# A vision tower on eight cores: one barrier instead of two ahead of its Mamba block, and a re-ordered start and first direction of the scan

## The chip, the cores and the metric

The kernel runs on the 8 cores of one Trainium2 chip. Every core takes 8 of the 64 images and runs the same program on them; the cores exchange nothing. The metric is the device time in microseconds (us) of the slowest core.

## The reference, cut to what matters

A tokenizer (a 4x4 convolution, a deformable convolution with bilinear sampling, two batch norms and leaky ReLUs) makes 36 tokens of 192 features per image. Four residual blocks follow: Mamba in both directions, a routed attention with a feed-forward net, rotary attention, and a mixture of 8 experts. The change touches the seam between tokenizer and Mamba, and Mamba itself:

```python
h = tok(x, ...)
h = h + attn(layernorm(h), ...)            # the Mamba block
# inside: h' = LN(h); fwd = mamba(h'); bwd = flip(mamba(flip(h'))); out = h' + 0.5 * (fwd + bwd)
xz = h @ in_w.T;  u, z = split(xz)
u = silu(conv_b + causal depthwise conv of u over 4 taps)
dt, B, C = split(u @ xproj_w.T)
delta = softplus(dt @ dt_w.T + dt_b);  A = -exp(A_log)
# for every token t, 384 channels, 16 states s:
hst = exp(delta_t * A) * hst + (delta_t * u_t) * B_t
y_t = sum_s(hst * C_t)
y = (y + u * D) * silu(z);  return y @ out_w.T
```

## The kernel before

Five engines run their own instruction streams and meet at semaphores. In this kernel every stream is written out by hand, so the order in the code is the order on the engine: `pe` is the matrix engine (TensorE, PE), `act` ScalarE, `dve` VectorE, `pool` GpSimd, `sp` the queue that issues all DMAs.

A core's 8 x 36 = 288 tokens are the free axis; the 384 inner channels of Mamba are three blocks of 128 partitions (k = 0, 1, 2). The recurrence over tokens is one scan instruction of VectorE over 3 x 288 = 864 elements. There are 32 such **units** n: 16 states in the forward direction (n = 0 to 15), then 16 in the backward one. In unit n

- ScalarE computes the decays exp(delta * A) with three activations into a PSUM tile `mb_hs` (`decays`, L1179), of which there are two, so it runs at most two units ahead;
- GpSimd multiplies `du` = delta * u by the row B_n (`mb_bu`, L1248), in a ring of four;
- VectorE scans (L1297). In 22 of the units (**own**) it then also multiplies by the row C_n (`times_c`, L1305). In the other 10 (n = 1, 4, 7, ..., 28, **pooled**) it scans into `mb_kept`, and GpSimd multiplies by C_n (L1234) after having made B-products three units further;
- PE adds the product to the sum in PSUM (`total`, `total_pooled`, L1066); VectorE may be two products ahead of it;
- the rows B_n and C_n are written to `bc_scratch` once per direction (`store`, L963) and are then loaded, spread over 128 partitions, 144 KB each, into rings of eight (L971, L979). Weights of later stages are loaded between them on the same queue (L992).

Since a scan runs over 8 images and 3 blocks at once, it has to start anew at every image: there delta gets 1e30 added (`FAR`, `starts_far`, L1273), so that the decay is 0.

**The head** of Mamba, from `xproj(0)` to the first scan: PE's product, ScalarE's copy `rows(0)` (L1142), a load of the activation table for Exp and Ln (L1189), exp of A_log (L1190), three `absolute`, `exponential`, `logarithm` (L1146, L1150, L1154), VectorE's `softplus` (L1262), `times_u` (L1267) and `starts_far` (L1273) for the three blocks, GpSimd's first product in three parts (L1240), ScalarE's first decays. `copy_gates` (L1133) frees the PSUM that PE needs for `other_conv` (L1004), the backward direction's convolution.

**The backward direction is prepared inside the forward scan**, at unit numbers written in the loops: on ScalarE `copy_conv` (L1137), the `Silu` of u between two table loads (L1213, L1214), `rows(1)` (L1142), `other_parts` and `other_softplus` (L1158 to L1164); on PE `xproj(1)` (L1013), `dt_(1)` (L1030), `skips(1)` (L1060); on VectorE `dt_rows(1)` (L1258) and `other_steps` (L1277 to L1283). On SP `store(1)` stands ahead of the load of B_16.

Between stages stands `give_back`: a barrier of all engines, a clear of the stage's semaphores by GpSimd, and a second barrier (L161 to L163). `layer_norm` opens Mamba and, later, the routed block; with `twice` it also makes `mr` (L748), which only ScalarE's x1 (L778) needs. `warm_up` is a run of products that nobody reads.

## Time and profile before

| | |
|---|---|
| median of 3 runs | 341.11 us (340.86 to 341.36) |
| the profiled execution | 339.61 us |
| its span on the slowest core (core 5) | 338.3 us |
| spans of the eight cores | 334.5 to 338.3 us |
| busy: PE, VectorE, ScalarE, GpSimd | 283.3, 232.7, 158.2, 108.0 us |
| tokenizer; Mamba; the three later blocks (rounded) | 0 to 84; 84 to 207; 207 to 338 us |

The span is the time from the first to the last instruction on a core; what lies around it is the 1.3 us to the execution's own time. Times in the rows are us from the span's start. A row of the timeline gives start, duration, engine, line, operation, output<-inputs and, in brackets, how long the engine was idle before it and who ended that wait.

### The profile page before, as it was taken

The numbers are of one execution on the slowest core, as the hardware profiler recorded it, in microseconds if no ns is written. First come the engines' busy times: TensorE is split into PE (matmuls) and PEld (weight loads), VectorE is DVE, ScalarE is ACT, GpSimd is POOL, SyncE is SP. The second block draws the span as 40 slices with busy tenths as digits, with TensorE's granted clock in tenths as the row PEclk, the third lists the DMA queues.
The fourth block names the chain that finished last, engine by engine and source line by source line (L and its number), as shares of the span: only waits on it lengthen the run. The fifth ranks groups of instructions, "written<-read, shape, count | busy, mean of one in ns | idle before, by whom it ended". The sixth has DMA issues, their size and how long they took to land. (4 is left out here: it accounts for less than half of the span.)

```text
span 338.3 us, 4992 instructions; the slowest of 8 cores (334.5 to 338.3 us)
## 1 busy us (share of the span) xinstructions
PE 283.3 (84%) x1824; PEld 201.0 (59%) x1824; DVE 232.7 (69%) x401; ACT 158.2 (47%) x317; POOL 108.0 (32%) x80
## 2 busy tenths in 40 slices
PE   8897699796896959895665587997999889899997
PEld 7466578595764724452222246676878468677665
DVE  0969996971447876999999984292635585559651
ACT  2879965500465673744544442632253244443210
POOL 1000000000207985979999902530120370000000
PEclk9979979799996996787999999996999999999999
DMA  6866930000005993689798000000000000000000
GB/s 140 200 140 164 226 92 29 28 15 0 2 15 120 275 245 45 128 170 170 142 221 184 1 0 0 2 21 10 0 3 0 0 16 14 2 1 2 0 0 26
DMA packets 19367, 24.11 MB, mean 71 GB/s; under 512 B 6567, under 2 KB 16062, under 8 KB 19216
## 3 DMA queue, kind: packets, MB, share of 16 engines
q1 hardware_dynamic: 19344, 23.81, 31.7%
q8 instruction: 14, 0.23, 0.3%
q14 instruction: 9, 0.07, 0.1%
HBM read 23.00 MB, written 0.33 MB: 69 GB/s over the span
## 5 line engine op out<-in xcount | busy, mean ns | idle before, releaser
L1248 POOL TENSOR_TENSOR mb_bu<-mb_du,mb_b_row 128x864 f32<-128x864 f32 x31 | 61.5, 2011 | 1.9 <-DVE mb_du L1280 1.9
L1066 PE MATMUL mb_ps_y<-mb_prod,ident 128*128 128x512 f32 (+1 forms) x88 | 42.3, 611 | 22.7 <-DVE mb_prod L1305 22.7
L1297 DVE TENSOR_TENSOR_SCAN mb_hs<-mb_hs,mb_bu 128x864 f32<-128x864 f32 x22 | 42.9, 1949 | 3.2 <-ACT mb_hs L1179 3.1
L1066 PEld LDWEIGHTS mb_ps_y<-mb_prod,ident 128*128 128x128 f32 x88 | 16.8, 208 | 46.3 <-DVE mb_prod L1305 32.9
L431 PE MATMUL tok_ring<-tok_wts,tok_stem_pt 120*32 120x432 f32 (+1 forms) x240 | 37.4, 584 | 2.3 <-DVE tok_wts L667 2.3
L432 PE MATMUL tok_ring<-tok_wts,tok_stem_pt 120*32 120x144 f32 (+1 forms) x240 | 35.3, 307 | 0.0
L1179 ACT ACTIVATE mb_hs<-mb_free,mb_a_neg 128x288 f32<-128x288 f32 x48 | 20.1, 472 | 21.7 <-DVE mb_prod L1305 18.6
L432 PEld LDWEIGHTS tok_ring<-tok_wts,tok_stem_pt 120*32 120x32 f32 (+1 forms) x240 | 28.0, 118 | 3.5
L798 POOL TENSOR_TENSOR R<-R,mb_x 96x576 f32<-96x576 f32 x1 | 1.4, 1401 | 88.3 <-ACT mb_x L778 88.3
L1179 ACT ACTIVATE mb_hs<-mb_delta,mb_a_neg 128x288 f32<-128x288 f32 x48 | 21.5, 491 | 12.5 <-DVE mb_prod L1305 5.9
L667 DVE TENSOR_TENSOR tok_wts<-tok_wts,tok_coords_b 120x2880 f32<-120x2880 f32 (+3 forms) x12 | 25.9, 2158 | 0.4
L2101 PE MATMUL exp_ps<-ahead_eln_feat,w_exp_w 96*128 96x288 f32 x96 | 24.7, 411 | 0.2 <-DVE exp_hh L2252 0.2
L542 ACT ACTIVATE tok_wts<-tok_coords_b,tok_pix_xy 120x576 f32<-120x576 f32 x35 | 24.7, 769 | 0.0
L1305 DVE TENSOR_TENSOR mb_prod<-mb_hs,mb_c_row 128x864 f32<-128x864 f32 x22 | 23.3, 1057 | 0.8
L1234 POOL TENSOR_TENSOR mb_prod_p<-mb_kept,mb_c_row 128x864 f32<-128x864 f32 x10 | 20.1, 2006 | 5.2 <-DVE mb_kept L1297 5.1
L2101 PEld LDWEIGHTS exp_ps<-ahead_eln_feat,w_exp_w 96*128 96x128 f32 x96 | 17.8, 190 | 6.4 <-issue 1.2
L1297 DVE TENSOR_TENSOR_SCAN mb_kept<-mb_hs,mb_bu 128x864 f32<-128x864 f32 x10 | 19.5, 1947 | 1.8 <-ACT mb_hs L1179 1.8
L431 PEld LDWEIGHTS tok_ring<-tok_wts,tok_stem_pt 120*32 120x32 f32 (+1 forms) x240 | 16.0, 114 | 3.1 <-DVE tok_wts L667 3.1
L663 DVE TENSOR_SCALAR tok_wts<-tok_wts 120x2880 f32<-120x2880 f32 (+3 forms) x12 | 13.8, 1154 | 3.5 <-ACT tok_wts L542 3.5
L1066 PE MATMUL mb_ps_y<-mb_prod_p,ident 128*128 128x512 f32 (+1 forms) x40 | 16.1, 526 | 0.0
L2180 ACT ACTIVATE exp_h<-exp_ps,w_exp_b 128x288 f32<-128x288 f32 (+1 forms) x14 | 6.2, 497 | 16.9 <-PE exp_ps L2101 16.9
L549 ACT ACTIVATE tok_sampled<-tok_ring 128x432 f32<-128x432 f32 x8 | 4.2, 524 | 19.6 <-PE tok_ring L432 19.6
(409 smaller groups left out, 582.5 us busy)
## 6 DMA issues: line engine op xcount, KB each, us to landing
mb_c_row<-bc_scratch SPq DMA_DIRECT2D x31, 144.0 KB, 8.6
mb_b_row<-bc_scratch SPq DMA_DIRECT2D x30, 144.0 KB, 7.6
tok_coords_b<-offset_scratch SPq DMA_DIRECT2D x7, 540.0 KB, 8.0
w_exp_w<-in_e_w SPq DMA_DIRECT2D x6, 384.0 KB
tok_w_dcn<-in_dcn_w SPq DMA_DIRECT2D x1, 1152.0 KB, 8.1
w_mlp_w<-in_ffn_w SPq DMA_DIRECT2D x2, 576.0 KB
tok_patches<-in_patches SPq DMA_DIRECT2D x6, 168.0 KB, 4.2
w_inp_w<-in_in_w SPq DMA_DIRECT2D x1, 576.0 KB
```

The lines of the kernel that those rows point to most:

```text
L431: pe.matmul(out[c * QUAD:(c + 1) * QUAD, 0:MAIN], lhs, w[0:rows, k, 0:MAIN], start=k == 0, stop=k == KT - 1)
L432: last = pe.matmul(out[CHUNKS * QUAD:P, c * REST:(c + 1) * REST], lhs, w[0:rows, k, MAIN:SMP], start=False, stop=k == KT - 1 and c == CHUN ...
L542: last = act.activation(y.rearrange("p (h s) -> p h s", h=2) if n == 0 else y, src, ACT.Abs, bias=pix_xy[:, 1 + k:2 + k])
L663: dve.tensor_scalar(y[:, a:b, :], y[:, a:b, :], 1.0, 1.0, ALU.min, ALU.subtract).then_inc(haty_done, 1)
L667: dve.tensor_tensor(w, w, coords_b[:, n, 1, :].unsqueeze(1).to_broadcast([PT, b - a, SMP]), ALU.mult).then_inc(wts_done, 1)
L1066: last = pe.matmul(ps_y[:, at_cols], ident[:], flat(x)[:, at_cols], start=n == 0, stop=n == UNITS - 1)
L1179: last = act.activation(hs[n % HS_RING][:, k * TOK:(k + 1) * TOK], (delta, delta1)[d][:, k, :], ACT.Exp, scale=a_neg[:, k, s:s + 1])
L1234: pool.tensor_tensor(prod_p[i % 2][:], kept[i % 2][:], c_row[n % ROW_RING][:].unsqueeze(1).to_broadcast([P, DT, TOK]), ALU.mult).then_inc( ...
L1248: pool.tensor_tensor(bu[n % RING][:], du[d][:], b_row[n % ROW_RING][:].unsqueeze(1).to_broadcast([P, DT, TOK]), ALU.mult).then_inc(bu_done, 1)
L1297: dve.tensor_tensor_scan(o, a, x, 0.0, ALU.mult, ALU.add).then_inc(scan_done, 1)
L1305: dve.tensor_tensor(prod[i % 2][:], hs[n % HS_RING][:, 0:YCOLS].rearrange("p (k t) -> p k t", t=TOK), c_row[n % ROW_RING][:].unsqueeze(1). ...
L2101: last = pe.matmul(bank[g][0:rows(q), 0:TOK], lhs, featT[:, h, :], start=h == 0, stop=h == 1)
```

## The change

It has nine parts.

1. The tokenizer ends with one barrier and no clear. Its semaphores (`m.taken`) go to `mamba`, whose `give_back` clears both sets.
2. Three filler products on PE ahead of that barrier.
3. `layer_norm` makes its three normalized tiles first and `mr` behind them (Mamba's and the routed block's).
4. The Exp/Ln table is loaded ahead of `rows(0)`; `exponential` and `logarithm` of a block come earlier in the order of the nine activations.
5. `starts_far` of the forward direction goes from VectorE to ScalarE, as an Identity with a bias of 1e30 held in a new tile `mb_far` that GpSimd sets. `softplus` and `times_u` now alternate without anything between them.
6. `copy_gates` stands behind unit 0's decays instead of inside them.
7. `copy_conv` 0, 1, 2 behind decays 1, 2, 3 (before: 1, 2, 2), the `Silu` behind decays 6 (before 3), `rows(1)` behind 9 (7), `other_parts` behind 11 (10), `other_softplus` behind 12 (11).
8. PE: `xproj(1)` behind the total of unit 6 (5), `dt_(1)` behind 8 (7), `skips(1)` behind 11 (9).
9. VectorE: `dt_rows(1)` behind unit 8 (6), `other_steps` behind 13 (12).

```diff
@@ tokenizer, PE
             for t in range(done, TILES):
                 deformed(t)
+            warm_up(pe, ps_off, ident, 3)
@@ tokenizer, its end
-        m.give_back()
+        nc.all_engine_barrier()
+    return m.taken
@@ layer_norm, VectorE
+            for t in range(TILES):
+                dve.tensor_scalar(x[:, t, :], ...).then_inc(normed, 1)
             if twice:
                 dve.scalar_tensor_tensor(out=mr[:], ...).then_inc(mr_done, 1)
-            for t in range(TILES):
-                dve.tensor_scalar(x[:, t, :], ...).then_inc(normed, 1)
@@ mamba
-        m = Mem(nc, ctx, "mb")
+        m = Mem(nc, ctx, "mb", taken)
+        far = m.sb("far", [P, 1])
@@ PE, in the loop over the units
-                if n == 5:
+                if n == 6:
                     xproj(1)
-                if n == 7:
+                if n == 8:
                     dt_(1)
-                if n == 9:
+                if n == 11:
                     skips(1)
@@ ScalarE
+            def starts_far(k):
+                act.wait_ge(du_done, k + 1)
+                starts = delta[:, k, 0:TOK:POS]
+                act.activation(starts, starts, ACT.Identity, bias=far[:]).then_inc(far_added, 1)
...
                 for k in range(DT):
+                    if n == 0:
+                        starts_far(k)
                     if d == 0:
-                        act.wait_ge(delta_done, min(k + 1 + (n == 0), DT))
-                    if n == 0 and k == 1:
-                        copy_gates()
+                        act.wait_ge(far_added, k + 1)
...
+            act.preload_act_table_set(EXP_LN)
             rows(0)
-            act.preload_act_table_set(EXP_LN)
@@ VectorE
-            softplus(0)
-            times_u(0)
-            softplus(1)
-            starts_far(0)
-            times_u(1)
-            softplus(2)
-            starts_far(1)
-            times_u(2)
-            starts_far(2)
+            for k in range(DT):
+                softplus(k)
+                times_u(k)
...
-                if n == 6:
+                if n == 8:
                     dt_rows(1)
-                if n == 12:
+                if n == 13:
                     other_steps()
```

ScalarE from the last forward `Silu` (L1129) to the decays of unit 1, before. `mb_delta<-mb_hs` is `absolute`, `mb_delta<-mb_delta` is `exponential` or `logarithm`, `mb_hs<-mb_delta,mb_a_neg` are decays, three to a unit.

```order
L1129 ACTIVATE mb_u<-mb_hs,w_scn_cols 128x288
L1142 ACTIVATE mb_dbl<-mb_hs 32x288
L1189 ACT_TABLE_LOAD
L1190 ACTIVATE w_scn_a_log<-w_scn_a_log 128x48
...
L1154 ACTIVATE mb_delta<-mb_delta 128x288 x2
L1179 ACTIVATE mb_hs<-mb_delta,mb_a_neg 128x288
L1133 ACTIVATE mb_z_gate<-mb_free 128x864
L1179 ACTIVATE mb_hs<-mb_delta,mb_a_neg 128x288 x5
```

The same place after the change (its line numbers are a few higher):

```order
L1132 ACTIVATE mb_u<-mb_hs,w_scn_cols 128x288
L1197 ACT_TABLE_LOAD
L1145 ACTIVATE mb_dbl<-mb_hs 32x288
L1199 ACTIVATE w_scn_a_log<-w_scn_a_log 128x48
...
L1157 ACTIVATE mb_delta<-mb_delta 128x288
L1163 ACTIVATE mb_delta<-mb_delta,mb_far 128x8
L1188 ACTIVATE mb_hs<-mb_delta,mb_a_neg 128x288
L1163 ACTIVATE mb_delta<-mb_delta,mb_far 128x8
L1188 ACTIVATE mb_hs<-mb_delta,mb_a_neg 128x288
L1163 ACTIVATE mb_delta<-mb_delta,mb_far 128x8
L1188 ACTIVATE mb_hs<-mb_delta,mb_a_neg 128x288
L1136 ACTIVATE mb_z_gate<-mb_free 128x864
```

The table load now comes ahead of the copy of the rows, three small activations stand between the decays of unit 0, and the gates' copy has moved behind them.

ScalarE from the decays of unit 1 to `rows(1)`, before (the first row holds two of unit 0 and three of unit 1):

```order
L1179 ACTIVATE mb_hs<-mb_delta,mb_a_neg 128x288 x5
L1137 ACTIVATE mb_u<-mb_free,w_scn_cols 128x288
L1179 ACTIVATE mb_hs<-mb_delta,mb_a_neg 128x288 x3
L1137 ACTIVATE mb_u<-mb_free,w_scn_cols 128x288 x2
L1179 ACTIVATE mb_hs<-mb_delta,mb_a_neg 128x288 x3
L1213 ACT_TABLE_LOAD
L1213 ACTIVATE mb_u<-mb_u 128x864
L1214 ACT_TABLE_LOAD
L1179 ACTIVATE mb_hs<-mb_delta,mb_a_neg 128x288 x12
L1142 ACTIVATE mb_dbl<-mb_free 32x288
```

And after:

```order
L1188 ACTIVATE mb_hs<-mb_delta,mb_a_neg 128x288 x3
L1140 ACTIVATE mb_u<-mb_free,w_scn_cols 128x288
L1188 ACTIVATE mb_hs<-mb_delta,mb_a_neg 128x288 x3
L1140 ACTIVATE mb_u<-mb_free,w_scn_cols 128x288
L1188 ACTIVATE mb_hs<-mb_delta,mb_a_neg 128x288 x3
L1140 ACTIVATE mb_u<-mb_free,w_scn_cols 128x288
L1188 ACTIVATE mb_hs<-mb_delta,mb_a_neg 128x288 x9
L1222 ACT_TABLE_LOAD
L1222 ACTIVATE mb_u<-mb_u 128x864
L1223 ACT_TABLE_LOAD
L1188 ACTIVATE mb_hs<-mb_delta,mb_a_neg 128x288 x9
L1145 ACTIVATE mb_dbl<-mb_free 32x288
```

The third `copy_conv` and the block of two table loads and the `Silu` have moved behind the decays of units 3 and 6, and `rows(1)` behind those of unit 9.

VectorE around `dt_rows(1)` (the `COPY`), before; a scan is listed as `SCALAR_TENSOR_TENSOR` into `mb_hs` or `mb_kept`:

```order
L1297 SCALAR_TENSOR_TENSOR mb_kept<-mb_hs,mb_bu 128x864
L1297 SCALAR_TENSOR_TENSOR mb_hs<-mb_hs,mb_bu 128x864
L1305 TENSOR_TENSOR mb_prod<-mb_hs,mb_c_row 128x864
L1297 SCALAR_TENSOR_TENSOR mb_hs<-mb_hs,mb_bu 128x864
L1305 TENSOR_TENSOR mb_prod<-mb_hs,mb_c_row 128x864
L1258 COPY mb_dbl<-mb_free 12x288
```

After, it stands two units further on:

```order
L1301 SCALAR_TENSOR_TENSOR mb_kept<-mb_hs,mb_bu 128x864
L1301 SCALAR_TENSOR_TENSOR mb_hs<-mb_hs,mb_bu 128x864
L1309 TENSOR_TENSOR mb_prod<-mb_hs,mb_c_row 128x864
L1268 COPY mb_dbl<-mb_free 12x288
```

Before, the copy followed unit 6 (the third unit of the piece shown); now it follows unit 8, and units 7 and 8 are done ahead of it.

## Rows read from the trace of the kernel before

**Rows 1.** Window: stretch, length, busy PE, PEld, VectorE, ScalarE, GpSimd (instructions), clock, DMA share, GB/s.

```profile
158.50:189.60 31.10, 20.03 (x49) 8.66 (x48) 30.82 (x21) 15.10 (x36) 31.10 (x17) 0.99 0.79 159
```

**Rows 2.** Timeline of VectorE: units 3, 4, 5 and `dt_rows(1)`.

```profile
116.62 1.97 DVE L1297 TENSOR_TENSOR_SCAN mb_hs<-mb_hs,mb_bu 128x864 f32<-128x864 f32 x1 [1.28 <-ACT mb_hs L1179]
...
121.52 1.96 DVE L1297 TENSOR_TENSOR_SCAN mb_kept<-mb_hs,mb_bu 128x864 f32<-128x864 f32 x1 [1.84 <-ACT mb_hs L1179]
123.39 1.94 DVE L1297 TENSOR_TENSOR_SCAN mb_hs<-mb_hs,mb_bu 128x864 f32<-128x864 f32 x1
...
132.53 0.45 DVE L1258 COPY mb_dbl<-mb_free 12x288 f32<-12x288 f32 x1 [3.15 <-PE mb_free L1013]
```

**Rows 3.** Barriers and clears by line: ns min/median/max, first and last start.

```profile
L161 DVEq EVENT_SEMAPHORE  x2: 21/21/21, 83.9 to 206.1; - x2
...
L162 POOLq EVENT_SEMAPHORE_RANGE_CLEAR  x2: 308/350/391, 84.1 to 206.3; - x2
...
L163 DVEq EVENT_SEMAPHORE  x2: 21/21/21, 84.6 to 206.9; - x2
```

**Rows 4.** Timeline at the seam: PE's first products behind it, `mr`, the normalized tiles.

```profile
84.75 2.83 PE L140 MATMUL mln_ps_t<-ident 128*96 128x128 f32 x24 [2.22 <-PEq L163]
...
86.61 0.16 DVE L748 SCALAR_TENSOR_TENSOR mln_mr<-mln_mv,mln_r 96x3 f32<-96x3 f32 x1
86.69 0.95 DVE L751 TENSOR_SCALAR mln_x<-R,mln_mv,mln_r 96x192 f32<-96x192 f32 x3
```

**Rows 5.** Timeline of ScalarE, the head: `rows(0)`, the table, `logarithm(0)`.

```profile
97.69 0.40 ACT L1142 ACTIVATE mb_dbl<-mb_hs 32x288 f32<-32x288 f32 x1 [1.10 <-PE mb_hs L1013]
98.11 1.28 ACT L1189 ACT_TABLE_LOAD   x1
...
101.22 0.45 ACT L1154 ACTIVATE mb_delta<-mb_delta 128x288 f32<-128x288 f32 x1
```

**Rows 6.** Timeline, the head's end: GpSimd's first product, the first scan.

```profile
102.80 0.79 POOL L1240 TENSOR_TENSOR mb_bu<-mb_du,mb_b_row 128x288 f32<-128x288 f32 x1 [10.63 <-DVE mb_du L1267]
...
107.22 1.97 DVE L1297 TENSOR_TENSOR_SCAN mb_hs<-mb_hs,mb_bu 128x864 f32<-128x864 f32 x1 [1.77 <-ACT mb_hs L1179]
```

**Rows 7.** `starts_far` by line: ns min/median/max, first and last start.

```profile
L1273 DVE TENSOR_SCALAR mb_delta<-mb_delta x3: 175/608/679, 102.9 to 105.3; 128x8 f32<-128x8 f32 x3
```

**Rows 8.** Timeline, rotary attention: VectorE's product of two SBUF tiles beside GpSimd.

```profile
275.08 1.41 POOL L2039 TENSOR_TENSOR R<-R,w_prj_b 96x576 f32<-96x576 f32 x1
...
275.42 1.53 DVE L1424 TENSOR_TENSOR aat_kb<-rot_k,w_msk_k 96x432 f32<-96x432 f32 x1
```

**Rows 9.** Timeline: `other_conv` on PE, `copy_conv(0)` on ScalarE.

```profile
106.43 8.38 PE L1004 MATMUL mb_free<-mb_u_pre,diag_taps 128*128 128x288 f32 x24 [3.11 <-ACT mb_z_gate L1133]
...
110.51 0.50 ACT L1137 ACTIVATE mb_u<-mb_free,w_scn_cols 128x288 f32<-128x288 f32 x1 [2.05 <-PE mb_free L1004]
```

**Rows 10.** Window ahead of `other_conv`; columns as in Rows 1.

```profile
105.00:106.00 1.00, 0.00 (x0) 0.00 (x0) 0.42 (x2) 1.00 (x2) 0.68 (x1) 0.50 0.28 103
```

**Rows 11.** Core 2, timeline of PE: `other_conv`.

```profile
107.69 5.63 PE L1004 MATMUL mb_free<-mb_u_pre,diag_taps 128*128 128x288 f32 x23 [3.10 <-ACT mb_z_gate L1133]
```

**Rows 12.** Timeline of PE, core 5: total of unit 5, `xproj(1)`.

```profile
126.48 3.25 PE L1066 MATMUL mb_ps_y<-mb_prod,ident 128*128 128x512 f32 x4 [3.58 <-DVE mb_prod L1305]
129.66 2.84 PE L1013 MATMUL mb_free<-mb_u,w_scn_w_x 128*64 128x288 f32 x6
```

**Rows 13.** Timeline of GpSimd: two of its C-products, three B-products between them.

```profile
184.28 2.00 POOL L1234 TENSOR_TENSOR mb_prod_p<-mb_kept,mb_c_row 128x864 f32<-128x864 f32 x1
...
192.16 2.00 POOL L1234 TENSOR_TENSOR mb_prod_p<-mb_kept,mb_c_row 128x864 f32<-128x864 f32 x1
```

**Rows 14.** Timeline: issue of the load of C_27, and the product that uses it.

```profile
171.23 0.43 SPq L979 DMA_DIRECT2D mb_c_row<-bc_scratch  x1
...
188.64 1.06 DVE L1305 TENSOR_TENSOR mb_prod<-mb_hs,mb_c_row 128x864 f32<-128x864 f32 x1
```

**Rows 15.** That load in the list of issues: last number, us to landing.

```profile
mb_c_row<-bc_scratch SPq DMA_DIRECT2D x1, 144.0 KB, 12.7
```

More of the change, by code:

```diff
@@ L1187, in _ @@
                 silu(k)
+            act.preload_act_table_set(EXP_LN)
             rows(0)
-            act.preload_act_table_set(EXP_LN)
             act.activation(a_log[:], a_log[:], ACT.Exp).then_inc(a_exp, 1)
             absolute(0)
+            exponential(0)
             absolute(1)
-            exponential(0)
+            logarithm(0)
+            exponential(1)
             absolute(2)
-            exponential(1)
-            logarithm(0)
+            logarithm(1)
             exponential(2)
-            logarithm(1)
             logarithm(2)
             act.wait_ge(a_done, 1)
+            act.wait_ge(far_set, 1)
             for n in range(UNITS):
@@ L1204, in _ @@
                 decays(n)
-                if n == 1:
-                    copy_conv(0)
-                if n == 2:
-                    copy_conv(1)
-                    copy_conv(2)
-                if n == 3:
+                if n == 0:
+                    copy_gates()
+                if 1 <= n <= DT:
+                    copy_conv(n - 1)
+                if n == 6:
                     act.wait_ge(item_copied, 1 + DT)
@@ L1214, in _ @@
                     act.preload_act_table_set(EXP_LN)
-                if n == 7:
+                if n == 9:
                     rows(1)
-                if n == 10:
+                if n == 11:
                     other_parts()
-                if n == 11:
+                if n == 12:
                     other_softplus()
@@ L1267, in times_u @@
                 dve.tensor_tensor(du[0][:, k, :], delta[:, k, :], u[0][:, k, :], ALU.mult).then_inc(du_done, 1)
-            def starts_far(k):
-                dve.wait_ge(du_done, k + 1)
-                starts = delta[:, k, 0:TOK:POS]
-                dve.tensor_scalar(starts, starts, FAR, None, ALU.add).then_inc(delta_done, 1)
             def other_steps():
@@ L2315, in tower @@
         diags = Diagonals(nc, ctx)
-        tokenizer(nc, A, R, ident, offD, early, weights["scn"], diags)
+        taken = tokenizer(nc, A, R, ident, offD, early, weights["scn"], diags)
         late, more = late_weights(nc, ctx, A)
         weights.update(more)
-        mamba(nc, weights, R, ident, bcD, late, diags)
+        mamba(nc, weights, R, ident, bcD, late, diags, taken)
         vals = Values(nc, ctx)
```

11 lines of the change are left out of this document (6 added, 5 removed).

## The prediction

> **What bounds the kernel now.** I read the spans of the cores first: 334.5 to 338.3 us, the same program on each, so what differs is each core's clock, and the slowest one counts. Then the windows of Mamba. In a steady stretch of four periods (a period is two own units and a pooled one) VectorE is busy 30.82 of 31.10 us and GpSimd 31.10 of 31.10 [rows 1]. A period is 31.10 / 4 = 7.78 us. A pooled unit takes 123.39 - 121.52 = 1.87 us of VectorE [rows 2], so an own one takes (7.78 - 1.87) / 2 = 2.96. No wait is left there, and the change does not touch this stretch. Its target is what lies ahead of it. The waits of VectorE between first and last unit show three: 1.28 us before the scan of unit 3, 1.84 before unit 4, both ended by ScalarE, and 3.15 before `dt_rows(1)`, ended by PE's `xproj(1)` [rows 2], together 6.27 us. Mamba's scans are one serial chain on VectorE, and the blocks behind Mamba need its result, so what VectorE saves here the end saves.
>
> **The change part by part.** All on core 5.
>
> *Barrier.* VectorE leaves the first barrier at 83.9 and the second at 84.6 [rows 3]: the second and the clear cost **0.7**. The clear of 0.31 us is not dropped but moves to Mamba's end, where the clear of 0.39 stands already; the code clears two separate ranges there, so **+0.33** with the gap. The fillers: 12 products take 2.83 us [rows 4], three take 0.7, inside the 2.22 us in which PE stood idle before the seam [rows 4], and VectorE's last token work is done later than they are. Cost 0; without that cover it would be 0.7.
>
> *Layer norm.* `mr` stands 86.69 - 86.61 = 0.08 us ahead of the tiles [rows 4]. Behind them it is needed only by x1, which ScalarE makes after its half of `featT`. **-0.08** in Mamba, -0.08 again in the routed block.
>
> *Head.* On the clock of before, `xproj(0)` is there at 97.69; the first scan starts at 107.22 [rows 5, 6]. The load of 1.28 us ran from 98.11, on the chain [rows 5]; now it begins when the last `Silu` is done (96.59, that is 97.69 less the idle 1.10) and ends at 97.88, so `rows(0)` comes 0.2 later and the chain behind it 1.1 earlier. `logarithm(0)` has three activations ahead of it instead of five, of 0.33 us each at pace, but ScalarE now catches up with PE's first `dt` product. I put it at 100.1 instead of 101.22. VectorE: `softplus(0)` 100.6, `du` 0 done at 101.5, then no `starts_far` between. That matters more than its 0.17 us: two of the three took 0.61 and 0.68 [rows 7], and the first, started at 102.94, ended 0.03 after GpSimd's product that had begun at 102.80 [rows 6]: it was held until GpSimd was done.
>
> The same hold threatens the new order. `du` 1 and `du` 2 are products of two SBUF tiles that now come up while GpSimd makes its first parts. Such a product of 0.59 us alone took 1.53 beside a GpSimd operation from 275.08 to 276.49, ending 0.46 behind it [rows 8]. So `du` 1, ready at 102.0, is held by GpSimd (101.55 to 102.34) until 102.34 and ends at 102.75; `du` 2 waits for 103.61 and ends at 104.0. ScalarE then adds the third 1e30 (0.25 us, by the 0.24 of its exp of 48 columns; bounds 0.17 as on VectorE and 0.50 as for 288 columns), the last decay ends at 104.85, GpSimd's third part at 104.86. First scan 104.9: **-2.3**; without the hold 104.4, **-2.8**; with 0.50 for each addition -1.8.
>
> The Trainium skill ("SBUF — State Buffer", Who interferes with whom) says that a VectorE instruction with two SBUF inputs and a GpSimd one that reads SBUF exclude each other for the whole instruction. By that rule the head gains 2.3, by free sharing 2.8; the trace's 1.53 us agrees with the rule. The skill ("ScalarE: Activation LUTs", What ACT_TABLE_LOAD costs) also puts a switch at 2.66 us with its drain, by which hiding this one would give 1.4 us more; here the load took 1.28 with 0.02 idle ahead of it, which is what the sum uses.
>
> *Forward units.* `copy_gates` now ends at about 105.7, three decays and 0.89 behind the third addition, so `other_conv` starts 0.7 earlier than at 106.43 [rows 9]. Its first block is the disputed cost. In core 5 the clock had fallen to 0.50, 1.2 GHz, while PE was idle for 3.11 us [rows 9, 10], and the block took 110.51 - 106.43 = 4.1 us; core 2 stayed at 2.4 GHz after the same idle of 3.10 and did all three in 5.63, so 1.9 each [rows 11]. The new idle is 2.4. By the windows of all the cores, five of eight were at 1.2 GHz in the microsecond from 105. ScalarE does `copy_conv(0)` ahead of decays 2, which scan 2 wants at 104.9 + 2.96 + 1.87 = 109.75. With the clock low: first block done at 109.85, decays 2 end at 111.6, scan 2 waits **1.9**. With the clock high: block done at 107.7, no wait. Before, this wait fell mostly into slack and then on scan 3, which vanishes (**-1.28**), since the third `copy_conv` now stands behind decays 3. The `Silu` with its two loads takes 3.5 us of ScalarE; behind decays 3 it cost 1.84. Behind decays 6 (which follow scan 4) it ends 3.4 + 3.5 = 6.9 after scan 4's start and decays 7 at 8.25, while scan 7 is due 1.87 + 2 x 2.96 = 7.8 after it: **-1.84 + 0.45**.
>
> *`xproj(1)`.* VectorE comes to `dt_rows(1)` 1.87 + 2.96 = 4.8 after the start of scan 7, some 5.3 after the product of unit 6. PE needs 1.7 + 1.45 at 2.4 GHz, 3.25 + 2.84 = 6.1 at 1.2 [rows 12]. High clock: no wait, **-3.15** [rows 2]. Low: 0.8 is left. ScalarE waits in `rows(1)` with decays 10 behind it, which need unit 8's product anyway. I take the high clock, as PE's idle of 3.58 ahead of this shrinks to some 1.6. `other_parts`, `other_softplus` and `other_steps` keep their distances of one unit; the routed work is unchanged.
>
> *Sum on core 5:* -0.7 - 0.08 - 2.3 - 1.28 - 1.84 - 3.15 + 0.45 + 1.9 + 0.33 - 0.08 = -6.75, **-6.8**. The profiled execution goes from 339.61 to 332.8; the median, 1.50 above it, from 341.11 to **334.3**.
>
> **What is late next.** GpSimd. Its period is 192.16 - 184.28 = 7.88 [rows 13], above VectorE's. From the end of its third part (104.86) it has six operations up to the B-product of unit 5, at 7.88 / 4 = 1.97 each: 116.7, against a scan due at 104.9 + 12.6 = 117.5. So 0.8 us of slack (2.7 with the wait at scan 2), and about as much at units 8 and 11. The rows: C_27 lands at 171.23 + 12.7 = 183.9 and is used at 188.64 [rows 14, 15], 4.7 of slack. The backward rows are stored after `rows(1)`, which now comes 3.4 us after the start of scan 7, by this count some 4 us earlier than before, while the product comes 6.8 earlier: 2 left.
>
> **Rivals.**
> - *A, forecast, 0.45:* as above, **334.3**, own range 333.0 to 335.6 (head -1.8 to -2.8, `xproj` wait up to 0.8).
> - *B, clock high in `other_conv` on every core that counts, 0.18:* the 1.9 falls away, **332.4**. For it: core 2 kept 2.4 GHz with a longer idle. Against it: one low core of eight is enough.
> - *C, the next in line takes a part, 0.22:* GpSimd, rows, or PE at 1.2 GHz around `xproj(1)` hold VectorE by 1 to 3 us: about **336.3**. For it: the slacks of 0.8 and 2 are thin.
> - *D, the moves only push the waits on, 0.06:* the ScalarE work (3.5 us of `Silu`, 3 us of copies) costs at the new places what it cost at the old; only seam, head and part of the rest stay: about **339**, down to no change at 341.1.
> - *E, slower, 0.09:* PE stays at 1.2 GHz through the forward units. Its three totals of a period take 3 x 3.25 = 9.75 us then [rows 12] against VectorE's 7.78, and VectorE, two products ahead at most, is paced by them: 2.0 us lost a period. The sum's 6.8 are used up after 3.4 such periods, 33 us; five give 334.3 + 10 = **344**. Against it: no low stretch in core 5's windows of Mamba was longer than about 7 us.
>
> **How the numbers follow.** 0.2% (0.7 us) is about what a measurement of this kernel can tell from no change. A, B and C hold 0.85; the range 331.9 to 338.0 takes them with the bounds of the unknown costs. Faster: A, B, C and most of D, 0.89; same 0.03; slower 0.08.
>
> **What the profile after would show.** VectorE out of the only barrier 0.7 earlier; two clears at Mamba's end. A table load directly behind the `Silu`. `du` 1 and 2 stretched beside GpSimd. First scan 3.1 us earlier on its clock. In the list of waits, none of 1.28, 1.84, 3.15; instead up to 1.9 before scan 2 (only where the window there shows 0.50) and 0.4 before scan 7. The units' end nearly 7 us earlier. I am wrong if a wait ended by GpSimd or a DMA stands in VectorE's list, or if `dt_rows(1)` still waits for PE.

## The result, and the profile after

The changed kernel takes **335.91 us** (median of 4 runs, 335.61 to 336.19), the kernel before beside it 340.99 (340.63 to 341.36): ratio 0.9854, 95% interval 0.9834 to 0.9873, a gain of 5.1 us. Forecast were 334.3 us and a gain of 6.8.

The profiled execution took 335.61 us. Its last core is core 0 with a span of 334.3; before it was core 5 with 338.3. All rows of after in this section are core 0's where nothing else is said. The experiments below ran on four other chips, on which in nearly every run some of the cores, often most, had a mean granted clock of 0.90 or less instead of over 0.92: the kernel before takes 347 to 349 us there, single cores are compared at like clocks, and a ratio counts the undisturbed runs of both kernels alone (only two of twelve for the units alone), so it is not the quotient of the medians beside it.

**The seam** answers to [rows 3, 4]. The timeline (start, duration, engine, line, operation; in brackets the idle time ahead and who ended it):

```profile
84.45 0.83 PE L140 MATMUL tok_ps_off<-ident 128*128 128x128 f32 x6
86.11 2.07 PE L140 MATMUL mln_ps_t<-ident 128*96 128x128 f32 x17 [0.83 <-PEq L712]
...
85.43 0.35 DVE L612 SCALAR_TENSOR_TENSOR R<-R 96x192 f32<-96x192 f32 x1
86.11 0.88 DVE L737 BATCH_NORM_STATS2 mln_stats<-R 96x6 f32<-96x192 f32 x3 [0.32 <-PEq L712]
```

VectorE waits 0.32 us for the barrier. On core 5 before, its idle there was 1.05:

```profile
83.35 0.35 DVE L611 SCALAR_TENSOR_TENSOR R<-R 96x192 f32<-96x192 f32 x1
84.75 0.36 DVE L735 BATCH_NORM_STATS2 mln_stats<-R 96x6 f32<-96x192 f32 x1 [1.05 <-PEq L163]
```

So the seam is 0.73 shorter, and TensorE's idle there falls from 2.2 to 0.8 us.

**The head** answers to [rows 5 to 7]:

```profile
97.37 0.50 ACT L1132 ACTIVATE mb_u<-mb_hs,w_scn_cols 128x288 f32<-128x288 f32 x1 [0.68 <-PE mb_hs L1007]
97.89 1.28 ACT L1197 ACT_TABLE_LOAD   x1
...
101.33 0.43 ACT L1157 ACTIVATE mb_delta<-mb_delta 128x288 f32<-128x288 f32 x1
...
98.97 0.45 DVE L1268 COPY mb_dbl<-mb_hs 12x288 f32<-12x288 f32 x1 [2.85 <-PE mb_hs L1016]
...
102.29 0.46 DVE L1277 TENSOR_TENSOR mb_du<-mb_delta,mb_u 128x288 f32<-128x288 f32 x1
...
103.25 0.75 DVE L1277 TENSOR_TENSOR mb_du<-mb_delta,mb_u 128x288 f32<-128x288 f32 x1
...
104.41 0.78 DVE L1277 TENSOR_TENSOR mb_du<-mb_delta,mb_u 128x288 f32<-128x288 f32 x1
106.16 1.97 DVE L1301 TENSOR_TENSOR_SCAN mb_hs<-mb_hs,mb_bu 128x864 f32<-128x864 f32 x1 [0.97 <-ACT mb_hs L1188]
...
102.89 0.79 POOL L1250 TENSOR_TENSOR mb_bu<-mb_du,mb_b_row 128x288 f32<-128x288 f32 x1 [9.41 <-DVE mb_du L1277]
104.08 0.79 POOL L1250 TENSOR_TENSOR mb_bu<-mb_du,mb_b_row 128x288 f32<-128x288 f32 x1 [0.39 <-DVE mb_du L1277]
```

The load stands directly behind the last `Silu`. From `dt_rows(0)` to the first scan it is 106.16 - 98.97 = 7.19 us; before, with `dt_rows(0)` at 97.69, it was 107.22 - 97.69 = 9.53. The second and third `du` took 0.75 and 0.78 where the first, with GpSimd idle, took 0.46.

**The forward units** answer to [rows 2, 9, 12]. Between first and last scan VectorE has two waits, one before the scan of unit 2 and one before that of unit 7; `dt_rows(1)` has none:

```profile
106.93 7.54 PE L1007 MATMUL mb_free<-mb_u_pre,diag_taps 128*128 128x288 f32 x24 [2.24 <-ACT mb_z_gate L1136]
...
112.26 1.97 DVE L1301 TENSOR_TENSOR_SCAN mb_hs<-mb_hs,mb_bu 128x864 f32<-128x864 f32 x1 [1.18 <-ACT mb_hs L1188]
...
126.46 1.96 DVE L1301 TENSOR_TENSOR_SCAN mb_kept<-mb_hs,mb_bu 128x864 f32<-128x864 f32 x1 [0.41 <-ACT mb_hs L1188]
131.29 0.43 DVE L1268 COPY mb_dbl<-mb_free 12x288 f32<-12x288 f32 x1
...
127.76 1.67 PE L1016 MATMUL mb_free<-mb_u,w_scn_w_x 128*64 128x288 f32 x6
...
107.50:111.00 3.50, 3.50 (x9) 2.60 (x8) 3.47 (x3) 1.13 (x4) 3.50 (x3) 0.51 0.63 176
158.50:189.60 31.10, 19.54 (x50) 8.46 (x49) 30.82 (x21) 15.06 (x37) 31.10 (x16) 1.00 0.65 142
```

The last two rows are windows (columns as in [rows 1]): in `other_conv` the granted clock was 0.51, that is the 1.2 GHz level, and the steady stretch has the same 30.82 us of VectorE as [rows 1]. `xproj(1)` ran at 2.4 GHz, 1.67 us. From the start of the first scan to the end of the last product of C the units take 88.19 us; before, on core 5, 93.2.

**Mamba's end.** Two clears stand there now, each with its drain (by line: ns min/median/max, first and last start), and VectorE's idle ahead of the routed block's statistics is 1.68 us:

```profile
L162 POOLq DRAIN  x2: 127/140/153, 200.1 to 200.5; - x2
L162 POOLq EVENT_SEMAPHORE_RANGE_CLEAR  x2: 308/351/394, 200.2 to 200.7; - x2
...
201.48 0.88 DVE L737 BATCH_NORM_STATS2 fln_stats<-R 96x6 f32<-96x192 f32 x3 [1.68 <-PEq L163]
```

Before it was 1.16, so this seam costs 0.52 more:

```profile
207.05 0.88 DVE L735 BATCH_NORM_STATS2 fln_stats<-R 96x6 f32<-96x192 f32 x3 [1.16 <-PEq L163]
```

**The rest of the kernel** was expected to stay as it was, and did not. From `fln_stats` to the end it is 132.8 us on core 0; before it was 131.3 on core 5. Nearly all the difference (1.4 of 1.5 us) lies ahead of the mask's arrival at VectorE. The page's core 0, then core 6 of the same execution, then core 5 of before:

```profile
227.16 0.34 PE L1501 MATMUL fat_ps_c<-val_spread,fat_probT 108*64 108x51 f32 x1 [3.30 <-DMA val_spread<-val_plain]
...
227.00:235.00 8.00, 7.84 (x56) 6.67 (x57) 1.18 (x4) 2.32 (x7) 0.00 (x0) 0.58 0.00 1
...
235.02 0.16 DVE L1781 COPY ffn_mask<-fat_ps_t 96x3 f32<-96x3 f32 x1 [4.56 <-PE fat_ps_t L1750]
```

```profile
199.46 0.88 DVE L737 BATCH_NORM_STATS2 fln_stats<-R 96x6 f32<-96x192 f32 x3 [1.68 <-PEq L163]
...
223.21 0.26 PE L1501 MATMUL fat_ps_c<-val_spread,fat_probT 108*64 108x51 f32 x1 [1.36 <-DMA val_spread<-val_plain]
...
221.00:228.30 7.30, 5.94 (x65) 4.99 (x64) 2.33 (x13) 3.48 (x12) 0.00 (x0) 1.00 0.05 11
...
228.27 0.16 DVE L1781 COPY ffn_mask<-fat_ps_t 96x3 f32<-96x3 f32 x1 [2.81 <-PE fat_ps_t L1750]
```

```profile
231.37 0.35 PE L1503 MATMUL fat_ps_c<-val_spread,fat_probT 108*64 108x51 f32 x1 [1.95 <-DMA val_spread<-val_plain]
...
232.10:239.30 7.20, 7.20 (x47) 6.02 (x43) 1.31 (x6) 2.32 (x7) 0.00 (x0) 0.60 0.01 2
...
239.17 0.16 DVE L1783 COPY ffn_mask<-fat_ps_t 96x3 f32<-96x3 f32 x1 [4.50 <-PE fat_ps_t L1752]
```

TensorE waits there for the transfer that spreads the values: 1.95 us before, 3.30 now, 1.36 on core 6. Counted from `fln_stats`, the mask comes after 239.17 - 207.05 = 32.1, after 33.5 and after 28.8 us. Two things differ: when the transfer has landed, and whether TensorE runs at 1.2 or 2.4 GHz behind the wait (granted clock 0.60, 0.58, and 1.00 on core 6).

### The profile page after: what moved, and what is told of

It is laid out like the page before. It is cut to its first block and busy times, and to the rows that moved or that the text cites. A ratio compares the mean times of both kernels' runs of the same rounds, so it can differ in the third digit from the quotient of the medians.

```text
span 334.3 us, 4993 instructions; the slowest of 8 cores (329.0 to 334.3 us)
## 1 busy us (share of the span) xinstructions
PE 279.7 (84%) x1830; PEld 200.1 (60%) x1830; DVE 232.7 (70%) x398; ACT 159.2 (48%) x320; POOL 108.0 (32%) x81
## 5 line engine op out<-in xcount | busy, mean ns | idle before, releaser
L1069 PE MATMUL mb_ps_y<-mb_prod,ident 128*128 128x512 f32 (+1 forms) x88 | 39.7, 581 | 21.4 <-DVE mb_prod L1309 21.4
L431 PE MATMUL tok_ring<-tok_wts,tok_stem_pt 120*32 120x432 f32 (+1 forms) x240 | 38.6, 602 | 2.7 <-DVE tok_wts L668 2.7
L432 PE MATMUL tok_ring<-tok_wts,tok_stem_pt 120*32 120x144 f32 (+1 forms) x240 | 36.4, 314 | 0.0
L432 PEld LDWEIGHTS tok_ring<-tok_wts,tok_stem_pt 120*32 120x32 f32 (+1 forms) x240 | 28.7, 121 | 4.0
L800 POOL TENSOR_TENSOR R<-R,mb_x 96x576 f32<-96x576 f32 x1 | 1.4, 1401 | 89.5 <-ACT mb_x L780 89.5
L1309 DVE TENSOR_TENSOR mb_prod<-mb_hs,mb_c_row 128x864 f32<-128x864 f32 x22 | 23.3, 1058 | 0.8
L431 PEld LDWEIGHTS tok_ring<-tok_wts,tok_stem_pt 120*32 120x32 f32 (+1 forms) x240 | 16.4, 116 | 3.5 <-DVE tok_wts L668 3.5
```

The lines of the kernel that those rows point to most:

```text
L431: pe.matmul(out[c * QUAD:(c + 1) * QUAD, 0:MAIN], lhs, w[0:rows, k, 0:MAIN], start=k == 0, stop=k == KT - 1)
L432: last = pe.matmul(out[CHUNKS * QUAD:P, c * REST:(c + 1) * REST], lhs, w[0:rows, k, MAIN:SMP], start=False, stop=k == KT - 1 and c == CHUN ...
L1069: last = pe.matmul(ps_y[:, at_cols], ident[:], flat(x)[:, at_cols], start=n == 0, stop=n == UNITS - 1)
L1309: dve.tensor_tensor(prod[i % 2][:], hs[n % HS_RING][:, 0:YCOLS].rearrange("p (k t) -> p k t", t=TOK), c_row[n % ROW_RING][:].unsqueeze(1). ...
```

## The experiments

```profile
q14 instruction: 1, 0.01, 1.6%
```

```profile
GB/s 0 0 0 0 0 0 36 377 109 50 0 0 0 0 0 17 2 0 0 0 0 0 0 0 0 0 0 0 0 0 9 9 5 5 0 0 13 0 7 0
...
q8 instruction: 1, 0.02, 3.6%
```

In the second row, forty slices of 0.06 us, the transfer's last packets (9 9 5 5) come 1.2 us behind the others; the 17 between them is the store of the mask's marks. In slices of 0.01 us, window 225.9 to 226.3, they are six packets of 272 bytes:

```profile
GB/s 0 0 0 0 0 0 0 0 0 0 0 27 0 0 0 27 0 0 27 0 0 27 0 0 0 0 27 0 0 27 0 0 0 0 0 0 0 0 0 0
```

The packet of code started at 224.66 and took 1.37 us, and the first of the six starts at its end. It is so on all six cores with the long wait: of the transfer's last 72 packets of 272 bytes, 66 come together, and the other six start 0.85 to 1.22 us behind them, within 0.02 us of the end of TensorE's packet. On cores 2 and 6, which wait 1.36 us, all 72 come together and that packet starts 0.15 us behind them.

That gave theory F (code fetch): the change shifts the engines' instruction streams against the data. Its rival M: the wait depends on the order and the clock phase in which Mamba ends.

### Undoing the seam, and the seam alone

The seam alone on the kernel before:

```
+            warm_up(pe, ps_off, ident, 3)
...
-        m.give_back()
+        nc.all_engine_barrier()
+    return m.taken
```

> Kernel before with the seam of the change alone: one barrier from tokenizer to Mamba, both semaphore ranges cleared at Mamba's end, three fillers ahead of the barrier. In the changed kernel six of eight cores came to the routed block's mask 1.2 to 1.4 us later after the block's first statistics than before, and only TensorE's wait for the values' transfer grew there (from 1.9 to 3.2 us). Theory F (code fetch): the seam shifts TensorE's instruction stream, so that one of its 16 KB code transfers, which lay behind the values' transfer, falls on its end and holds one DMA engine 1.3 us. Then this kernel shows the 3.2 us wait too, gains 0.7 at the seam and up to 1.4 more on the cores whose TensorE was at 1.2 GHz behind the seam, loses 0.5 at Mamba's end and 1.4 in the routed block: 340.5, between 339.7 and 341.5. Theory M (the wait grew because Mamba came to its end in other order or at another clock phase): the wait stays 1.9 here and the time is 339.5 or less.

Measured: 350.57 us against 347.36, ratio 1.005 (0.999 to 1.011). Core 5 of its profile, timeline and the queues in the window 230.5 to 232:

```profile
231.96 0.26 PE L1505 MATMUL fat_ps_c<-val_spread,fat_probT 108*64 108x51 f32 x1 [1.88 <-DMA val_spread<-val_plain]
...
q8 instruction: 1, 0.02, 4.0%
q14 instruction: 1, 0.01, 1.5%
```

Both transfers of code stand at the transfer's end and the wait is 1.88, not 3.2; it is 1.86 to 1.94 on all eight cores. Theory F misses here in its strong form: TensorE's code at that place is not enough. The 1.9 is what M forecast. The seam alone gains nothing in whole runs. In its place it saves 0.73 us, and at Mamba's end it hands 0.50 back (7.11 us from the last product of C to `fln_stats`, before 6.61). On five of the six cores at the lower clock the head also grew, to between 10.68 and 10.88 us from 9.53: `copy_gates`, which still stands inside unit 0's decays, waits there for TensorE's products of the gates, 6.27 us on core 3 where core 0 of after took 3.41.

The changed kernel with the old seam (the lines above with the signs turned round):

> The changed kernel with the old seam: two barriers, the clear between them, no fillers. Theory F: TensorE's stream is that of before up to Mamba, so the wait for the values' transfer in the routed block is back at about 1.9 us and that block at its old length (131.3 us from its statistics to the end instead of 132.8); the seam costs 0.7 more, Mamba's end 0.5 less, and half of the cores lose 1.4 behind the seam to the low clock. Sum on the core that is last: 335.9 + 0.7 - 0.5 - 1.5 + 0 to 1.4 = 334.6 to 336.0. Theory M: the wait stays 3.2 us; 335.9 + 0.7 - 0.5 + 0 to 1.4 = 336.1 to 337.5.

Measured: 339.94 us, ratio 0.976 (0.970 to 0.982). The wait is 1.37 to 1.51 us on six cores and below 0.8 on the other two. Neither the 1.9 of F nor the 3.2 of M: with the code of ScalarE and VectorE changed, queue 14's piece comes 1.2 us or more later than before, and TensorE's stays behind the wait, where it was before. The ratio is no worse than that of the changed kernel, 0.984 to 0.987 on three chips. By cores the old seam is 7.9 and 7.8 us below the kernel before on its chip (over 0.92 of the clock, and 0.86 to 0.90); one barrier without fillers, the next run, is 8.6 and 6.9 below. So that parts 1 and 2 shorten the whole kernel is not shown; what is shown is what they save and cost in their places.

The changed kernel without the fillers:

```
-            warm_up(pe, ps_off, ident, 3)
```

> The changed kernel without the three fillers ahead of the barrier. If the fillers keep TensorE's clock up behind the seam, the way from Mamba's statistics to dt_rows(0) is 14.3 us again on about half of the cores (12.9 on all with them), and the kernel is up to 1.4 slower, 337; if the shorter barrier alone does it, it stays 12.9 on all. Theory F: six instructions fewer in TensorE's stream than in the changed kernel may take the code transfer away from the values' transfer (then the routed block is 1.4 us shorter and the two cancel, about 336) or not; theory M expects no change in the routed block.

Measured: 341.89 us, ratio 0.980 (0.973 to 0.986). The way from the statistics to `dt_rows(0)` is 12.86 us on the four cores at over 0.92 of the clock and 15.05 on the other four, and the same two numbers come back in every kernel with one barrier and the new order of `mr`, with fillers and without. With two barriers it was 14.30 on the two cores at over 0.92 in the run of the head alone, and in the changed kernel with the old seam, also without fillers, 16.33 to 16.37 on six cores and 15.06 on two, all at the lower clock. So the shorter barrier keeps the clock up; the fillers do nothing there. The wait in the routed block is 1.36 to 1.52 on all cores.

### Fillers ahead of `other_conv`

```
...
             gates()
+            pe.wait_ge(row_copied, 2)
+            warm_up(pe, ps_y[:, 0:BANK], ident, 8)
```

> The changed kernel with eight fillers more on TensorE between the gates' products and other_conv, where it idles 2.2 us, on the first columns of the bank in which the sums start later. If the idle is what lowers the clock in other_conv, the low stretch at 107.5 us goes and with it the wait of 1.2 us before the scan of unit 2: -1.2. Theory F: 16 instructions more in TensorE's stream move the code transfer well ahead of the end of the values' transfer, the wait of 3.2 us falls to between 1.4 and 1.9, another -1.4; then about 333.3. With the clock alone 334.7. If neither holds, 335.9.

Measured: 346.13 us, ratio 0.989 (0.981 to 0.998), the least gain of all variants with the whole head and units, though its interval overlaps the changed kernel's. On the six cores at the lower clock the wait before the scan of unit 2 still stands, 1.88 to 3.02 us. On core 2 it is gone, as the clock theory wants. On core 3 it is gone too, and this stands in its place:

```profile
123.00:130.00 7.00, 6.31 (x11) 2.36 (x10) 6.83 (x5) 3.22 (x8) 7.00 (x5) 0.52 1.07 283
...
121.07 1.06 DVE L1311 TENSOR_TENSOR mb_prod<-mb_hs,mb_c_row 128x864 f32<-128x864 f32 x1 [2.10 <-issue]
122.18 2.27 PE L1069 MATMUL mb_ps_y<-mb_prod,ident 128*128 128x512 f32 x4 [3.71 <-DVE mb_prod L1311]
130.86 0.45 DVE L1270 COPY mb_dbl<-mb_free 12x288 f32<-12x288 f32 x1 [0.96 <-PE mb_free L1016]
```

The first 2.10 us go to the product of unit 5, whose row of C landed at 120.99 only. TensorE stood idle for 3.71 us until that product was done, its granted clock was 0.52 in the seven microseconds from 123, around `xproj(1)`, and VectorE waits 0.96 for that. Together they are 3.06 us. But core 2 of the result's profile has the same three things without these fillers: 3.63 us for the same row, 4.48 of idle on TensorE, and a clock of 0.50 from 124 to 130. Common to both is the late row. That the fillers moved the low stretch is not shown.

### The changed kernel once more, and again without the fillers

> The changed kernel once more, as the measure for the other three of this set on their chip. The wait of TensorE for the values' transfer in the routed block 3.2 us on most cores, with TensorE's 16 KB code transfer starting within 0.7 us before that transfer's last packets; 0.985 of before.

> The changed kernel without the three fillers. On the first chip its cores with an undisturbed clock had the way from Mamba's statistics to dt_rows(0) at 12.86 us as with the fillers, and the wait for the values' transfer was 1.4 to 1.5 us on all eight cores, with no low clock behind it. So theory F puts it below the changed kernel by the 1.8 us of that wait, and by up to 2.7 more on cores where the low clock then stays away: 0.975 to 0.981 of before. If the fillers are needed to hold the clock at the seam, it is slower than the changed kernel by up to 1.4 us (0.989).

Measured on one chip: changed 341.43 us, 0.987 (0.983 to 0.991); without fillers 340.71 us, 0.975 (0.970 to 0.980). The intervals lie apart, but single cores do not differ: medians 328.7 and 328.9 at over 0.92 of the clock, 338.2 and 337.6 at 0.86 to 0.90. That the fillers cost something is possible and not shown. What the first of these profiles shows is more: the same kernel as the one of the result, TensorE's code transfer at the same place (23.0 to 23.3 us behind `fln_stats` on five cores; 23.1 to 23.3 on four of the first profile's six, on the other two shifted with all the rest by 1.1), and no wait of 3.2 on any core:

```profile
223.14 0.26 PE L1501 MATMUL fat_ps_c<-val_spread,fat_probT 108*64 108x51 f32 x1 [1.35 <-DMA val_spread<-val_plain]
...
GB/s 0 0 0 0 0 0 0 0 61 126 358 31 0 0 0 0 16 2 0 0 0 0 0 0 0 0 0 0 0 0 0 0 0 0 0 0 0 19 0 0
...
q8 instruction: 1, 0.02, 2.5%
```

No late packets behind the 31. The recorded expectation of 3.2 us on most cores missed. So the 3.2 us is a matter of the program and the chip or the load together, presumably of whether the DMA engine that brings the code also carries a part of the values: the six late packets of the first profile look like one engine's share. The trace does not name engines, so this stays open. It also takes their force from the runs with the old seam and without fillers as tests of the 3.2 us, since the changed kernel without any edit can show 1.4. The difference between 1.9 with the old code and 1.4 with the new is not touched by that.

### Head and units apart

Parts 3 to 6 alone on the kernel before, then parts 7 to 9 alone. Their edits are those of the diff, the first with `starts_far` on ScalarE, the second with

```
-                if n == 6:
+                if n == 8:
                     dt_rows(1)
```

and its like for `copy_conv`, the `Silu` block, `rows(1)`, `xproj(1)`, `dt_(1)` and `skips(1)`.

> Kernel before with parts 4 to 6 of the change alone (the table load ahead of rows(0), the order of the softplus, starts_far on ScalarE, copy_gates behind the first decays, mr behind the tiles); seam, units' order and barriers as before. From dt_rows(0) to the first scan 7.2 us instead of 9.5 to 9.8: -2.3, and the waits before the scans of units 3 and 4 and at dt_rows(1) still there. Theory F: ScalarE's and VectorE's code streams are those of the changed kernel, so the 8 KB code transfer leaves the end of the values' transfer and the wait there is 1.4 us instead of 1.9, and the low clock behind it may stay away: another -0.5 to -3.3. So -2.4 to -5.7 in all; by the old reckoning -2.4 alone.

> Kernel before with the moves of the forward units alone (a copy_conv behind each of decays 1 to 3, the Silu block behind decays 6, xproj(1), dt_(1), skips(1), rows(1), other_parts, other_softplus, dt_rows(1) and other_steps later). The waits of 1.28, 1.84 and 3.15 us go, one of up to 1.9 before the scan of unit 2 and one of 0.4 before unit 7 come: -3.9 where the clock in other_conv is low, as predicted, up to -5.8 where it is not. Copy_gates is still ahead of the first scan's second decays. The routed block is as before (wait of 1.9 us).

Measured: head alone 346.37 us, ratio 1.001 (0.996 to 1.006); units alone 342.95 us, 0.977 (0.972 to 0.982). The head's way is 7.20 us on its two cores at full clock, as in the changed kernel. But the units got longer by the same amount, 95.4 us, and VectorE's waits on core 4 say why:

```profile
112.27 1.97 DVE L1302 TENSOR_TENSOR_SCAN mb_hs<-mb_hs,mb_bu 128x864 f32<-128x864 f32 x1 [2.52 <-ACT mb_hs L1186]
116.48 1.97 DVE L1302 TENSOR_TENSOR_SCAN mb_hs<-mb_hs,mb_bu 128x864 f32<-128x864 f32 x1 [1.15 <-ACT mb_hs L1186]
121.38 1.96 DVE L1302 TENSOR_TENSOR_SCAN mb_kept<-mb_hs,mb_bu 128x864 f32<-128x864 f32 x1 [1.84 <-ACT mb_hs L1186]
132.33 0.45 DVE L1269 COPY mb_dbl<-mb_free 12x288 f32<-12x288 f32 x1 [3.09 <-PE mb_free L1014]
```

The three waits of [rows 2] are all there, 6.1 us, and the head's 2.3 us have become a fourth of 2.52, before the scan of unit 2, which waits for `other_conv`. With the units alone, core 0 has two waits of 0.40 and 0.41 left and its units take 87.6 us. The head pays only once the units are put right. How much it pays then the ratio of the units alone, from few runs, does not tell; by cores they stand at 331.4 and 340.4, the changed kernel on the same chip at 328.7 and 338.2, so head and seam together add 2.7 and 2.2 us. Per core, head alone is still 1.9 to 2.1 below the kernel before, most likely out of its routed block, since head and units together are as long as before: queue 14's piece comes 0.9 us later, the wait is 1.35 to 1.55 on all cores, and the mask comes 28.6 to 32.0 us behind `fln_stats` (30.9 to 32.2 in the profile of before). With the units alone it is 1.82 to 2.08 on all eight and queue 14's piece is where it was, as in the kernel before.

### Clearing early, and later copies

The tokenizer's semaphores are cleared by GpSimd directly behind the one barrier and only released at Mamba's end; no fillers. In the second kernel each `copy_conv` also stands one unit later.

```
...
+    nc.gpsimd.sem_clear(range(ids[0], ids[-1] + 1))
     return m.taken
...
-                if 1 <= n <= DT:
-                    copy_conv(n - 1)
+                if 2 <= n <= DT + 1:
+                    copy_conv(n - 2)
```

> The changed kernel without fillers, and with the tokenizer's semaphores cleared by GpSimd directly behind the one barrier, where it has nothing to do until 102 us, instead of as a second range at Mamba's end. From the last C product to the routed block's statistics 6.6 us instead of 7.1 on undisturbed cores: -0.5 against the kernel without fillers (0.9752 and 0.9798 of before in two sets), so 0.974 to 0.978 of before. If the clear on GpSimd delayed Mamba's start, the seam would show it (0.32 us now).

> As e9, and each copy_conv one unit later (behind decays 2, 3 and 4), so that decays 2 no longer wait for other_conv's first block. The wait before the scan of unit 2 (0.5 to 1.5 us on undisturbed cores, 2.5 on disturbed ones) goes: -0.5 to -1.5 against e9, 0.970 to 0.975 of before. Rival: other_conv(2) now waits for the later copy and the sums behind it come later, so that VectorE waits in a product of units 3 to 5 instead (up to 2.7 us where the clock is low), or for the rows of C, which one core of the changed kernel's profile had to wait for 3.6 us; then it is no better than e9.

> The changed kernel as the measure for e9 and e10 on their chip: 0.985 to 0.987 of before. Whether the wait for the values' transfer is 3.2 us (as in six cores of its first profile) or 1.4 to 1.5 (as in all cores of the second) is open; theory F needs the code transfer at its end for the 3.2, but the second profile shows that it is not enough.

Measured: 341.82 us, 0.986 (0.979 to 0.993); 342.64 us, 0.984 (0.978 to 0.991); the changed kernel 342.33 us, 0.984 (0.980 to 0.989). Whole runs do not tell the three apart. In this third profile of the changed kernel the wait for the values is 1.37 to 1.53 us on all cores. The early clear does what it should: from the last product of C to `fln_stats` 6.64 us instead of 7.12, and the seam stays 0.32. The later copies remove the wait before the scan of unit 2, and on core 0 of that profile the rival is there, in the product of unit 3 behind TensorE's sums:

```profile
122.56 1.06 DVE L1311 TENSOR_TENSOR mb_prod<-mb_hs,mb_c_row 128x864 f32<-128x864 f32 x1 [2.12 <-PE mb_ps_y L1071]
```

On core 6, whose clock was high, no wait but the 0.4 before unit 7 is left. Its units took 87.0 us against 87.8 in the kernel with the early clear alone; on the cores at the lower clock the means are 89.8 and 89.5. So the later copies gain 0.8 us where the clock is high and nothing where it is low.

> The kernel of e9 once more, alone with the kernel before. On its first chip nearly all cores ran with a granted clock of 0.88; its eight cores above 0.92 had a median span of 326.9 us, against 337.1 for the kernel before and 330.7 for the changed one on that chip, while the ratio of whole runs (0.9856, interval 0.979 to 0.992) could not tell it from the changed kernel. If the gain over the changed kernel is real it shows on undisturbed cores again (326 to 328) and the ratio on a quieter chip is 0.970 to 0.978; if it was chance among eight cores, the ratio is 0.985 again and the undisturbed cores stand at 329 to 331.

Measured: 341.56 us beside 348.77 for the kernel before, a quotient of 0.979 without an interval; its 28 cores at over 0.92 have a median of 328.4. That is between the two cases. No variant beats the changed kernel both in whole runs and core by core on one chip; early clearing has 0.5 us shown in its place and no loss found.

The cores of all runs, apart by mean granted clock (median span in us, number of cores):

```
                         over 0.92    0.86 to 0.90   ratio to before
before, four sets        337.2-337.8  344.8-345.3    1
seam alone               337.3 (32)   346.4 (58)     1.005
changed, old seam        329.3 (10)   337.0 (38)     0.976
changed, no fillers      328.6 (14)   337.9 (30)     0.980
  second chip            328.9 (24)   337.6 (24)     0.975
changed, conv fillers    330.1 (14)   340.6 (38)     0.989
changed, second chip     328.7 (24)   338.2 (32)     0.987
changed, third chip      330.7 (8)    338.7 (40)     0.984
head alone               335.9 (46)   343.0 (49)     1.001
units alone              331.4 (58)   340.4 (38)     0.977
early clear              326.9 (8)    337.4 (51)     0.986
  second chip            328.4 (28)   336.4 (20)     0.979, without an interval
late copies              326.7 (14)   338.0 (42)     0.984
```

The time is that of the last of eight cores, and one core in eight with a bad phase decides it. On the result's chip all 32 cores of the changed kernel ran at over 0.92, with a median of 331.8; on the two later chips it was 328.7 and 330.7, 6.4 to 9.1 below the kernel before on the same chip.

## Why the prediction was right or wrong, step by step

Where the change works, the mechanism forecast in A is what happened; the forecast gain was 1.7 us above the measured one, and the step that failed is the sentence "the routed work is unchanged". By the number alone rival C, 336.3, is nearer to 335.91 than A's 334.3, and A's own range ends at 335.6; but C's hold of VectorE inside the units came on core 2 alone, and what was lost on the last core was lost elsewhere. (The lower end of that range is also not what its terms give: 334.3 - 0.5 = 333.8, not 333.0.)

- *Barrier, -0.7, and fillers at no cost:* -0.73. Not foreseen: before, four of the eight cores came out of the seam at 1.2 GHz and needed 14.30 us instead of 12.94 to `dt_rows(0)` (core 6 of before, window 87 to 90: granted clock 0.50). After it is 12.86 on all eight. On those four the seam was worth 1.4 more; core 5, on which the sum was made, was not one of them.

```profile
87.00:90.00 3.00, 3.00 (x16) 3.00 (x15) 1.97 (x12) 0.21 (x1) 0.00 (x0) 0.50 0.02 5
```

- *Second clear, +0.33:* +0.52. The size was off: the second range brings a drain of 0.15 with it, which the sum left out.
- *`mr`, -0.08:* -0.08, 12.94 to 12.86.
- *Head, -2.3:* -2.34. `logarithm(0)` comes 2.36 us behind the start of `dt_rows(0)` instead of 3.53 (1.17, forecast 1.1). The third `du` ends 6.22 behind it, where 104.0 - 97.69 = 6.31 was forecast. Both stretched products end 0.32 us behind the end of GpSimd's product, against 0.46 for one alone: they were held nearly to its end, as forecast. The trace agrees here, but for 0.14 us, with the Trainium skill ("SBUF — State Buffer", Who interferes with whom), by which the two exclude each other: 0.75 and 0.78 against 0.46. The additions took 0.30 each, forecast 0.25.
- *The three waits, -1.28, -1.84, -3.15:* all gone, on core 0 and on the other seven.
- *Before scan 7, +0.45:* 0.41.
- *Before scan 2, +1.9:* 1.18 on core 0, with the clock at 0.51 as assumed. The stretch of 1.2 GHz began at 107.5, 0.6 us after `other_conv` did, so its first block took 110.49 - 106.93 = 3.56 us and not the 4.1 of before. The condition was right, the size 0.7 too large; on cores 1 and 3, whose clock was at 0.50 from 105 to 107.5, the wait is 1.40.
- *B:* did not come. Every core had a low stretch between 104 and 111 and waits 0.69 to 1.40 us before scan 2.
- *Next in line (C):* the rows, on one core. Core 2 waited 3.63 us before the product of unit 5, whose row of C landed at 123.56 only, and needed 91.3 us for its units; it was not the last core. This is the sign by which the forecast called itself wrong, "a wait ended by GpSimd or a DMA", on one core of eight. The forecast looked at the slack of units 27 and 16, not 5.

```profile
123.64 1.06 DVE L1309 TENSOR_TENSOR mb_prod<-mb_hs,mb_c_row 128x864 f32<-128x864 f32 x1 [3.63 <-issue]
```

- *D and E:* E did not come. D is what the head does by itself (2.3 gained, 2.5 waited).

The account of the spans: from the end of VectorE's last tokenizer operation to `fln_stats` it was 207.05 - 83.70 = 123.35 us on core 5 before and is 201.48 - 85.78 = 115.70 on core 0, so **-7.65**, where the same terms of the forecast give -6.67. Of this the terms above give -7.31; the other 0.34 stands in the forward units, in no wait of the list. The rest of the kernel is **+1.54** longer (1.4 of it in the routed block's wait and what follows), and core 0 had come out of the tokenizer **+2.08** later than core 5 before, at 85.78. Together -4.0, the difference of the spans. The change did more than was forecast where it works, and part of it was lost in two places that it does not touch: in the routed block's wait, most likely through the shift of code against data, and through which of eight cores is last. That the three misses leave only 1.7 us is luck.

What the runs showed for the first of these: in all 24 cores of the three kernels with the old code on ScalarE and VectorE in the head (before, seam alone, units alone) the wait was 1.82 to 2.10, with a code transfer of queue 14 at the transfer's end. In the kernels with the new code it was 1.33 to 1.55 or less on every core but six. The six are in the result's own profile, 3.16 to 3.30, with TensorE's 16 KB there instead. That TensorE's transfer must be there is consistent with all runs; that it suffices is refuted by three of them. For the 0.5 us between the old code and the new only the coincidence is shown: the packets of the values are not recorded late in the kernels with the old code, only the landing is. Behind this wait the clock was low on fourteen of the sixteen cores in the two first profiles and not on the two with 1.36, but the length of the wait does not decide it: with the seam alone seven of eight cores waited 1.86 to 1.94 us and stayed at 1.00, and core 5 of the head alone waited 1.51 and fell to 0.51. What decides it is open.

## What to carry to other kernels

Two changes on one chain aren't additive: a gain ahead of a row of waits is only as large as the waits behind it allow, so the waits are removed first and the head is then shortened (head alone 1.001 of before; behind the units, with the seam, 2.2 to 2.7 us a core). Adding or removing a few instructions early in a program shifts the transfers of code against the data a hundred microseconds later, with waits that differ by 0.5 us and once by 1.8 here, and the low-clock stretches move too; read the parts that the edit does not touch, on all cores, before crediting or blaming it. Fillers that remove a low stretch need not gain: here the wait went on two of eight cores, one of these two then waited 3.06 us for other things, and the kernel was no faster.
